# A graph layer with residual and layer norm: two of eight rows added on TensorE, 24 look-ups made by matmul, early pairs split on ScalarE, row variances of a chunk merged by four instructions

### What does this kernel compute?

```python
out_deg = jnp.maximum(segment_sum(ones, src, n), 1.0)
in_cnt  = segment_sum(ones, dst, n)
t1  = x @ W1
msg = t1[src] + x[src] * x[dst] @ W2
msg = msg / (jnp.sqrt(out_deg[src]) * jnp.sqrt(out_deg[dst]))[:, None]
embed = jnp.where(in_cnt[:, None] > 0, t1 + segment_sum(msg, dst, n), 0) + b
embed = jax.nn.leaky_relu(embed, negative_slope=0.01)
embed = embed / jnp.maximum(jnp.linalg.norm(embed, axis=1, keepdims=True), 1e-12)
return layernorm(x + embed)          # over the 256 of a row, eps 1e-5
```

### Which lines change?

From chunk 11 on, VectorE adds the constant to six of the eight rows; TensorE makes the other two in PSUM (the constant as three bf16 parts, then the rows through the identity), and ScalarE copies them to the chunk before VectorE takes their statistics. Eight merges of row statistics become four instructions on all eight rows. For 24 tiles the degrees of the destinations are picked by matmul (a one-hot of the low digit times the table of counts) and by one VectorE instruction that finds the high digit in the result; their 24 indirect transfers go. ScalarE's work on an early pair is cut in two, and its second half is done inside the next dense step. One source buffer of 20 pairs is given up, the constant and the bias are kept once, and the sums of pairs within the dense stage use one PSUM bank.

```diff
+    RT = 2
...
+    FIRST_T = LS + 4
...
+    GT = 3
+    BY_T = range(168, 192)
...
+    XP, DP = 19, 34
     KX, KD = 2 * XP, 2 * DP
     EARLY = 12
-    XLEAD, DLEAD = 28, DP - 2
+    XLEAD, DLEAD = 27, DP - 2
...
+    look_step = {}
+    for i in range(len(BY_T)):
+        n = LS + 13 + 3 * i
+        while ("pair", (n - FIRST_PAIR) // EVERY) == order[order.index(("dense", n)) + 1]:
+            n += 1
+        look_step[n] = i
+    assert len(look_step) == len(BY_T)
...
+        ps_x, ps_c = ps[2], ps[6][0:1, 0:D]
+
+        ps_t, ps_look = ps[1], ps[6][:, 0:HI]
+        both = pairs_in - 2
+        ps_s = [ps[0] if q <= both else ps[(q - both) % 2] for q in range(PAIRS)]
...
-                    pool.wait_ge(s_look[g % NL], 32 * LT * (g // NL))
+                    pool.wait_ge(s_look[g % NL], 16 * looks_in(g - NL))
                 for t in range(LT * g, min(LT * (g + 1), USED)):
-                    for k in range(2):
+                    for k in range(1 if t in BY_T else 2):
...
                 act.wait_ge(s_var, c + 1)
-                nc.scalar.activation(std[0:pc, slot, 0:rc], mv[0:pc, slot, 0:rc, 1], ACT.Sqrt,
+                nc.scalar.activation(std[0:pc, slot, 0:rc], var[0:pc, c % 2, 0:rc], ACT.Sqrt, scale=1.0 / D,
                                      bias=eps[0:pc, :]).then_inc(s_std, 1)
...
                     highs(k)
+                if with_t(c):
+                    act.wait_ge(s_added_t, count_t(c))
+                    nc.scalar.activation(xy[:, c % NX, R - RT:R, :].rearrange("p r d -> p (r d)"), ps_t[:, :],
+                                         ACT.Copy).then_inc(s_copied_t, 1)
                 if is_chunk(c - 2):
                     dense_norm(c - 2, 0, R - 3)
                 if is_chunk(c - 1):
                     dense_std(c - 1)
+                if pair_open:
+                    pair_end(pair_open.pop())
                 if is_chunk(c - 2):
...
                     squares(q - 5)
                 if is_pair(q - 8):
                     edge_std(q - 8)
+
+            def pair_end(q):
                 if is_pair(q) and q < PAIRS - 1:
                     carry(2 * q + 1)
...
+            pair_open = []
             for kind, n in order:
                 if kind == "dense":
                     if n == LS + 1:
                         table_root()
+                    if n == max(look_step) + 3:
+                        act.wait_ge(s_found_all, 1)
+                        nc.scalar.activation(look[:, BY_T[0]:BY_T[-1] + 1, 1], found[:, :], ACT.Sqrt).then_inc(s_look_t, 1)
                     dense_step(n)
                 else:
                     pair_step(n)
+                    if n < pairs_in:
+                        pair_open.append(n)
+                    else:
+                        pair_end(n)
 
         @block.vector
...
+                dve.wait_ge(s_clip, 1)
+                setup(nc.vector.tensor_copy(counts[:, :, 0, 0:HI], root[:, :, :]))
+                nc.vector.tensor_tensor(counts[:, :, 1, 0:HI], root[:, :, :], counts[:, :, 0, 0:HI],
+                                        ALU.subtract).then_inc(s_counts, 1)
+
+            def low_one_hots(j):
+                dve.wait_ge(s_low_k, 16 * (j + 1))
+                if j >= 1:
+                    dve.wait_ge(s_looked, GT * j)
+                for m in range(2):
+                    last = nc.vector.tensor_scalar(low_oh[:, m, :], low_k[:, :], low_at[:, m:m + 1], None, ALU.is_equal)
+                last.then_inc(s_low_oh, 1)
+
+            def find(i):
+
+                dve.wait_ge(s_looked, i + 1)
+                nc.vector.scalar_tensor_tensor(out=ps_look, in0=hi_row[:, 0:HI], scalar=hi_of[:, i:i + 1], in1=ps_look,
+                                               op0=ALU.is_equal, op1=ALU.mult,
+                                               accum_out=found[:, i:i + 1]).then_inc(s_found, 1)
+                if i == len(BY_T) - 1:
+                    dve.wait_ge(s_found, i + 1)
+                    nc.vector.memset(found[0:1, :], 1.0).then_inc(s_found_all, 1)
+
             def dense_step(c):
                 counted = range(PER_STEP * c, min(PER_STEP * (c + 1), BATCHES)) if c >= 0 else range(0)
+                if c + 1 in look_step and look_step[c + 1] % GT == 0:
+                    low_one_hots(look_step[c + 1] // GT)
                 if is_chunk(c):
                     slot = c % NX
                     pc, rc = parts(c)
                     dve.wait_ge(s_load[slot], 16 * (c // NX + 1))
-                    rows = xy[0:pc, slot, 0:rc, :]
-                    nc.vector.tensor_tensor(rows, rows, ps_cst[0:pc, :, :].to_broadcast([pc, rc, D]),
+                    ra = rc - RT if with_t(c) else rc
+                    rows = xy[0:pc, slot, 0:ra, :]
+                    nc.vector.tensor_tensor(rows, rows, ps_cst[0:pc, :, :].to_broadcast([pc, ra, D]),
                                             ALU.add).then_inc(s_added, 1)
                 for k in counted[:len(counted) // 2]:
                     one_hots(k)
-                if is_chunk(c - 1):
-                    slot = (c - 1) % NX
-                    pc, rc = parts(c - 1)
-                    dve.wait_ge(s_bst, c)
-                    for r in range(rc):
-                        last = nc.vector.bn_aggr(mv[0:pc, slot, r, :], bst[0:pc, (c - 1) % 2, r, :])
-                    last.then_inc(s_var, 1)
-                row_sums(c, 0, R - 3)
+                merge(c - 1)
+                if c - 1 in look_step:
+                    find(look_step[c - 1])
+                row_sums(c, 0, 1)
+                merge_squares(c - 1)
+                row_sums(c, 1, 2)
+                merge_end(c - 1)
+                row_sums(c, 2, R - 2)
                 if not counted:
                     recip(c - 1)
-                row_sums(c, R - 3, R)
+                row_sums(c, R - 2, R)
                 for k in counted[len(counted) // 2:]:
                     one_hots(k)
                 if counted:
@@ -711,8 +865,33 @@
                     pc, rc = parts(c - 1)
                     dve.wait_ge(s_recip, c)
                     nc.vector.scalar_tensor_tensor(
-                        out=nmr[0:pc, slot, 0:rc], in0=mv[0:pc, slot, 0:rc, 0], scalar=-1.0,
+                        out=nmr[0:pc, slot, 0:rc], in0=halves[0:pc, (c - 1) % 2, 0:rc, 0], scalar=-0.5,
                         in1=rstd[0:pc, slot, 0:rc], op0=ALU.mult, op1=ALU.mult).then_inc(s_rstd, 1)
+
+            def merge(c):
+
+                if is_chunk(c):
+                    pc, rc = parts(c)
+                    st = bst[0:pc, c % 2, 0:rc, :]
+                    dve.wait_ge(s_bst, c + 1)
+                    nc.vector.tensor_tensor(apart[0:pc, c % 2, 0:rc], st[:, :, 1], st[:, :, 4], ALU.subtract).then_inc(s_apart, 1)
+                    nc.vector.tensor_tensor(halves[0:pc, c % 2, 0:rc, :], st[:, :, 1:3], st[:, :, 4:6], ALU.add).then_inc(s_halves, 1)
+
+            def merge_squares(c):
+                if is_chunk(c):
+                    pc, rc = parts(c)
+                    at = apart[0:pc, c % 2, 0:rc]
+                    dve.wait_ge(s_apart, c + 1)
+                    nc.vector.scalar_tensor_tensor(out=apart2[0:pc, c % 2, 0:rc], in0=at, scalar=D / 4.0, in1=at,
+                                                   op0=ALU.mult, op1=ALU.mult).then_inc(s_apart2, 1)
+
+            def merge_end(c):
+                if is_chunk(c):
+                    pc, rc = parts(c)
+                    dve.wait_ge(s_halves, c + 1)
+                    dve.wait_ge(s_apart2, c + 1)
+                    nc.vector.tensor_tensor(var[0:pc, c % 2, 0:rc], apart2[0:pc, c % 2, 0:rc],
+                                            halves[0:pc, c % 2, 0:rc, 1], ALU.add).then_inc(s_var, 1)
 
             def row_sums(c, first, last):
                 if is_chunk(c):
@@ -720,6 +899,8 @@
                     pc, rc = parts(c)
                     if first == 0:
                         dve.wait_ge(s_added, c + 1)
+                    if last == R and with_t(c):
+                        dve.wait_ge(s_copied_t, count_t(c))
...
             def edge_weights(g):
-                dve.wait_ge(s_look[g % NL], 32 * (LT * (g // NL + 1) - (1 if g == LOOKS - 1 else 0)))
+                dve.wait_ge(s_look[g % NL], 16 * looks_in(g))
+                if LT * (g + 1) > BY_T[0]:
+                    dve.wait_ge(s_look_t, 1)
...
+                if t % 2 == 0 and looked_before("pair", t // 2) > 0:
+                    pe.wait_ge(s_found, looked_before("pair", t // 2))
...
-                if h == 0 and q >= 2:
-                    pe.wait_ge(s_ab, q - 1)
+                if h == 0 and q >= 1:
+                    pe.wait_ge(s_ab, q if q <= both else q - 1)
+                    if q == both + 1:
+                        pe.wait_ge(s_copied_t, count_t(CHUNKS - 1))
...
+            def add_constant(c):
+
+                if count_t(c) > 1:
+                    pe.wait_ge(s_copied_t, count_t(c) - 1)
+                pe.wait_ge(s_load[c % NX], 16 * (c // NX + 1))
```

(145 more changed lines are left out.)

### Where does the old version spend its time?

How to read it: one execution, slowest core, us unless ns; L and a number is a source line. 1 busy time by engine, 2 the same in 40 slices (tenths; PEclk the granted TensorE clock), 3 DMA queues, 4 the chain that set the end, 5 groups by cost and what they waited for, 6 DMA issues and landing times.

```text
span 1274.6 us, 16668 instructions
## 1 busy us (share of the span) xinstructions
PE 755.4 (59%) x3665; PEld 511.0 (40%) x3665; DVE 1049.4 (82%) x3727; ACT 869.1 (68%) x2192; POOL 956.4 (75%) x995
## 2 busy tenths in 40 slices
PE   3775000021122222232219999999999999999991
PEld 1442000010011111121106776776667767766670
DVE  6999999999999999999976666666676666666673
ACT  3797887778778777788875555556555555665553
POOL 7777777777777777777767777777777777777775
PEclk9898555555566666666659999999999999999996
DMA  8577999999999999999862333333444334434321
GB/s 296 175 274 252 369 416 372 389 397 334 381 371 351 394 349 355 354 342 346 324 247 87 105 109 111 116 115 114 119 119 118 119 117 121 120 118 120 115 93 68
DMA packets 87516, 292.93 MB, mean 230 GB/s; under 512 B 29265, under 2 KB 43962, under 8 KB 62584
## 3 DMA queue, kind: packets, MB, share of 16 engines
q1 hardware_dynamic: 32072, 116.46, 26.3%
q10 hardware_dynamic: 14368, 102.81, 19.5%
q0 software_dynamic: 40976, 72.60, 18.7%
HBM read 168.19 MB, written 128.72 MB: 233 GB/s over the span
## 4 chain that ended last, share of the span: by engine, by line
DVE 48%; PE 41%; DMA 4%; POOL 3%; ACT 2%; issue 2%; SPq 0%; ACTq 0%; POOLq 0%; DVEq 0%
PE ps L911 22%; DVE bst L724 19%; DVE xy L690 16%; PE ps L883 7%; PE ps L872 7%; DVE mv L699 4%; DMA out_dram<-xd,six 3%; PE ps L896 3%; DVE oh_lo L668 3%; POOL out_dram L420 2%; PE ps L905 2%; ACT xy L471 1%; DVE oh_hi L666 1%; DVE rstd L733 1%; PE ps L863 1%
## 5 line engine op out<-in xcount | busy, mean ns | idle before, releaser
L409 POOL DMA_INDIRECT look<-degree_root_table,tix x394 | 373.0, 947 | 120.2 <-issue 120.2
L471 ACT ACTIVATE xy<-xy,nmr,rstd 128x256 f32<-128x256 f32 (+1 forms) x783 | 404.3, 587 | 72.4 <-DVE nmr L713 68.9
L911 PE MATMUL ps<-w_sb,ab 128*128 128x256 f32 x1584 | 386.0, 399 | 0.0
L872 PE MATMUL ps<-xs,match 128*1 128x256 f32 x394 | 123.8, 397 | 436.8 <-ACT xs L528 278.6
L911 PEld LDWEIGHTS ps<-w_sb,ab 128*128 128x128 f32 x1584 | 305.5, 198 | 65.3 <-issue 24.6
L724 DVE BATCH_NORM_STATS2 bst<-xy 128x6 f32<-128x256 f32 (+1 forms) x783 | 266.1, 401 | 0.0
L420 POOL DMA_INDIRECT out_dram<-xd,six x197 | 198.3, 1007 | 64.9 <-issue 53.6
L390 POOL DMA_INDIRECT xs<-in_x_dram,rix x197 | 194.6, 988 | 60.8 <-issue 57.3
L690 DVE TENSOR_TENSOR xy<-xy,ps 128x2048 f32<-128x2048 f32 x98 | 222.9, 2274 | 0.0
L401 POOL DMA_INDIRECT xd<-in_x_dram,rix x182 | 174.2, 957 | 55.5 <-issue 55.5
L872 PEld LDWEIGHTS ps<-xs,match 128*1 128x1 f32 x394 | 17.3, 80 | 488.9 <-issue 488.4
(11 more groups left out here) (81 smaller groups left out, 926.2 us busy)
## 6 DMA issues: line engine op xcount, KB each, us to landing
xy<-in_x_dram SPq DMA_DIRECT2D x97, 1024.0 KB, 8.8
out_dram<-xy ACTq DMA_DIRECT2D x97, 1024.0 KB, 8.4
kr<-edge_keys SPq DMA_DIRECT2D x99, 128.0 KB, 3.2
look<-degree_root_table,tix POOLq DMA_INDIRECT x394, 6.0
xs<-in_x_dram,rix POOLq DMA_INDIRECT x197, 2.9
out_dram<-xd,six POOLq DMA_INDIRECT x197, 2.4
xd<-in_x_dram,rix POOLq DMA_INDIRECT x182, 2.9
xy<-in_x_dram SPq DMA_DIRECT2D x1, 672.0 KB, 8.8
```

Source lines behind the costliest of these rows:

```text
L409: nc.gpsimd.indirect_dma_start(look[:, t, k:k + 1], None, table, bass.IndirectOffsetOnAxis(ap=tix[:, t, k:k + 1], axis=0)).then_inc(s_look ...
L471: ins = nc.scalar.activation(xy[0:pc, slot, r, :], xy[0:pc, slot, r, :], ACT.Identity, scale=rstd[0:pc, slot, r:r + 1], bias=nmr[0:pc, slo ...
L872: nc.tensor.matmul(ps_c, match[:, t // 2 % NM, t % 2, 0:1], xs[:, t % KX, :], start=True, stop=True).then_inc(s_csum, 1)
L911: last = nc.tensor.matmul(acc, ab[:, q % NA, m, h, k, :], w_sb[:, m, k, :], start=False, stop=(h == 1 and m == 1 and k == KB - 1))
```

### How fast was the old version?

| stretch, us | VectorE busy | ScalarE busy | GpSimd busy | TensorE busy | granted TensorE clock | DMA share | GB/s |
|---|---|---|---|---|---|---|---|
| 200 to 250 | 50.00 | 39.58 | 37.80 | 0.00 | 0.50 | 0.99 | 375 |
| 450 to 500 | 50.00 | 39.23 | 37.89 | 17.95 | 0.64 | 0.95 | 352 |
| 700 to 900 | 136.10 | 117.19 | 152.66 | 200.00 | 1.00 | 0.38 | 112 |
| whole span | 1049.4 | 869.1 | 956.4 | 755.4 | 0.798 | | 230 |

### What did the forecast say?

VectorE bounded the dense stage before, ScalarE after, at 5.2 to 5.3 us a step. Plain steps give 16 to 20 us, early-pair steps 10 us, less 4 us: 22 to 26 us earlier, 1254 us, range 1243 to 1268 us.

### Did it help?

Slower: a run takes 1.9% more time than it did.

The changed kernel took 1301.85 us (median of 4 runs, 1300.02 to 1304.71) against 1277.56 us before (4 runs): a ratio of 1.0193, 95% interval 1.017 to 1.0215. It is 24.3 us slower. The profile after is of an execution of 1303.41 us.

What follows compares the result with a forecast made beforehand.

Steps and rivals of the forecast that it cites:

- The step that failed: Dense stage: 4 us taken off the gain for set-up and waits among TensorE, ScalarE and VectorE around early pairs.
- the strongest way to a slower kernel: Early pairs: two rows added behind 16 products, ScalarE and VectorE waiting some 5 us twice a pair; 1284 us; slower 0.08.
- VectorE's and ScalarE's steps: Dense stage: VectorE would need 4.66 us a step; ScalarE, the new limit, 5.2 to 5.3 us.
- plain steps: Dense steps without an early pair: some 80, each 0.2 to 0.25 us shorter, 16 to 20 us in all.
- 0.8 us at the pair: The 12 dense steps with an early pair: about 0.8 us gained each, 10 us in all.
- The searches: VectorE, dense stage: 24 searches in PSUM with one-hot rows and set-up add some 15 to 20 us.
- as foreseen (30 us): GpSimd: 24 fewer look-ups end 30 us earlier, less a later start, so the scatters follow.
- the pair stage keeps its length: After the dense stage: pair stage unchanged in length, so the end moves by the dense stage's whole gain, 22 to 26 us.

### Why was the prediction wrong?

**The forecast** was 1254 us, 24 us faster; the kernel took 1301.85 us, 24 us slower.

**The main cause** is a chain of 11.8 us on TensorE around each early pair. From chunk 11 on ScalarE, and VectorE behind it, need TensorE's two added rows in every dense step, and TensorE works in program order: the addition for the step after next stands behind a pair's sums, transposes and 16 products. The sums now wait for VectorE's combination of the pair before, since the addition took their second PSUM bank. So ScalarE waits 5.46 us at such a pair, and VectorE, at the same time, 5.15 us for a look-up there. With the products placed behind the addition and the look-up, and no instruction added or left out, the kernel took 1267.98 us. With the second bank given back and the products left in front, the dense stage's last addition came at 633.35 us, against 674.14 us in the changed kernel and 649.76 us before (that variant as a whole took 1352.51 us, because its constant in SBUF held GpSimd up). The Trainium skill, "PSUM — Partial Sum Buffer", section "Engine vs sequencer instructions", says that matmuls start and complete in program order; the trace agrees, with the addition starting at 472.3 us, as the products ended.

**The step that failed** is the one that took off 4 us for set-up and for waits between TensorE, ScalarE and VectorE together. No row gave that figure, and the waits turned the sign: moving the products alone gave back 34 us. They begin with the first products, behind step 49. The changed kernel was 7.9 us late at chunk 7 (its variants 2.7 to 5.2 us), but by chunk 50 that was made up, its addition starting at 360.54 us against 364.25 us before; from there to chunk 97 it took 313.60 us in place of 285.51 us. The place behind the products had been named as the strongest way to a slower kernel, priced at 1284 us, with 0.08 for every slower outcome together. It was in the diff, and the pair's length on TensorE was in the trace; they belonged into the sum. That price is not added up either: waits of 5 us twice at each of 12 pairs are 120 us, less what the steps in between make up. What was not priced at all is the lost bank, the line in which sums of early pairs wait one combination more.

**VectorE's and ScalarE's steps** were sized well: 4.66 us foreseen for VectorE and 4.74 us seen, 5.2 to 5.3 us for ScalarE and 5.13 us seen where nothing holds it up. But a step near ScalarE's limit has no slack to make up a wait of 5 us before the next pair. And even without that wait the gain is smaller than forecast: with the products behind, six pairs with their steps took 185.46 us, 0.5 us a pair under before (188.35 us), where 1.6 to 1.8 us had been put (four plain steps of 0.2 to 0.25 us and 0.8 us at the pair). The plain steps are also 75, not some 80: from chunk 11 on there are 87 steps, 12 of them with a pair.

**A limit left out of the sum** is the transfers. Between 143 and 268 us, ahead of the pairs, the DMA engines have a busy share of 1.00 in the kernel before, in the changed one and in the one with the products behind, and move 398 to 401 GB/s. The changed kernel's chain of waits there goes three times through the store of a chunk and the load that follows it into the same buffer, 57 of some 120 us. Once, in start us, us, what:

```profile
212.34 8.96 DMA out_dram<-xy
221.32 10.25 DMA xy<-in_x_dram
...
232.29 2.02 PE ps L1122 x2
...
234.93 2.45 ACT xy L571 x5
```

From chunk 11 to chunk 34 the kernel with the products behind took 123.11 us in place of 126.00 us before, 0.13 us a step where 0.2 to 0.25 us had been put. Before the change the DMA share was as high while VectorE never paused, so a second limit lay close behind the first. No run lifts the transfers, so how much of the gain they held back is not shown.

**The searches** were put at 15 to 20 us with one-hot rows and set-up. With VectorE adding all rows again they cost about 28 us by a count from the trace: 24 times 0.60 us, 3.7 us for one-hot rows, 10.3 us of waiting for TensorE; that kernel took 1292.88 us, still slower than before. With indirect look-ups put back instead, and the addition kept, 1292.36 us. Neither part is the loss alone, and taking either out recovers some 9 us; the order of TensorE recovers 34 us.

**GpSimd** freed 34 us, as foreseen (30 us), but nothing could use it: its last look-up starts at 627.37 us, and it then waits 64.65 us for work of the other engines. That the pair stage keeps its length was nearly right: the last addition moved by 24.4 us, and the end of the profiled execution by 27.0 us.

### What carries over to other kernels?

When a small piece of every step moves to an engine that also does rare, long work, read that engine's queue around the long piece: the small piece arrives when all in front of it is done. Place it ahead of the long piece, and count what else it takes away, here a PSUM bank whose loss tied the long piece to another engine. A wait that did not matter while another engine was the limit is priced anew once work depends on what is behind it. And before a gain on one engine is counted, look whether another limit, here the transfers, already stands at its full share.

### What did the runs show of the hardware?

In the kernel with the second bank given back and the constant in SBUF, VectorE's addition took as long as with the constant in PSUM (1.75 and 1.74 us), but GpSimd's indirect transfers stretched. From the timeline of that kernel, an addition and transfers around it:

```profile
485.50 0.94 POOL L507 DMA_INDIRECT look<-degree_root_table,tix  x1 [0.30 <-issue]
...
486.49 1.75 DVE L845 TENSOR_TENSOR xy<-xy,cst_sb 128x1536 f32<-128x1536 f32 x1
...
486.75 2.31 POOL L507 DMA_INDIRECT look<-degree_root_table,tix  x1 [0.30 <-issue]
```

The one that began in the addition took 2.31 us and ended 0.8 us behind it. So do the transfers at the four neighbouring additions (1.35 to 1.95 us), while those between additions take 0.94 us. All look-ups have a mean of 1193 ns there and 946 ns with the constant in PSUM; the first scatter came at 740.23 us in place of 692.96 us, and the kernel took 1352.51 us. The Trainium skill, "SBUF — State Buffer", section "Who interferes with whom", says that a VectorE instruction with two SBUF inputs contends with a GpSimd instruction that reads SBUF; the trace agrees, 2.31 against 0.94 us.

TensorE's clock differed with its waits. In the changed kernel it idled 2.98 us ahead of the pair's sums, had a granted clock of 0.50 (1.2 GHz) in them, and 0.61 in the products, which took 5.97 us. Where the second bank let the sums go ahead, the products had 1.00 (2.4 GHz) and took 3.72 us. So the wait in front of the pair may have lengthened the chain behind it, too; no run changed that wait alone.
